# A gated delta-rule kernel whose main loop runs over four chunks instead of one

## The chip, the cores and the metric

One core of a Trainium2 chip runs the whole program. The metric is the device time of one execution, in microseconds (us).

## The reference

`x` has 8 sequences of 512 tokens and 256 columns. The reference adds half of a feed-forward block, then an attention block, then half of the same feed-forward block again:

```python
x = x + 0.5 * ffn(layernorm(x))          # silu(gate) * up, 256 -> 768 -> 256
x = x + attn(layernorm(x))
x = x + 0.5 * ffn(layernorm(x))
# attn, 16 heads of 128: q, k, v = silu(conv4(x @ W) + b); alpha, beta = sigmoid(...)
#   err = S k - v;  S = alpha * S - beta * err k^T;  o = S q      token by token
#   o = layernorm(o) * ln_w + ln_b, times sigmoid(x @ Wg);  then o @ Wo
```

## The kernel before

The recurrence is not run token by token. A sequence is cut into `NC` = 4 chunks of 128 tokens, and `U` = 4 heads are worked on together, so that there are `SEQ` = 32 pairs of head group and sequence and `STEPS` = 128 chunks. Chunk `t` is chunk c = `t % 4` of its pair. Between a first phase (the first feed-forward block, up to about 170 us) and a last one (the second block), the engines run over these chunks.

For one chunk the work is this. TensorE projects four tiles of tokens ahead for a later pair (`project(t, j, part)`, L3862: two matmuls of 512 columns a part, three parts a tile; j = 0 to 2 are tiles of k, q and v, j = 3 the gate). VectorE finishes each k, q or v tile with three taps of the convolution (`tap(t, j, d)`, L1949). VectorE makes the decays with one scan over 516 elements (`decays`, L1846), and `system` (L1855) and `mixing` (L1865) multiply the products of `gram_k` and `gram_q` with them. GpSimd rounds the system (`system16` L1352, `system_low` L1374) and makes the start of an inverse (`first_inverse` L1364), which a DMA transposes (`turn_base`). Six levels then double the inverted blocks: `level_a` (L3683) on TensorE, a masked copy on VectorE (L1876), `level_b` (L3695, L3697) on TensorE, a copy on ScalarE (L2861). The inverse solves for the update: `first_solution`, a copy on ScalarE, `check_solution` (L3754, L3756), `residual` on VectorE (L1886), `correction` (L3766), `corrected` on VectorE (L1893). `read` (L3792, L3793) makes the output rows, `update` and VectorE's `new_state` (L1905; a plain copy L1910 for c = 0) the next state. The rows are normed: `statistics` (L1918) and `aggregated` (L1926) on VectorE, `root` (L1417 to L1422) on GpSimd, `normed` (L2885) on ScalarE, `out_turned` (L3806) on TensorE, `affine` (L2895) on ScalarE, `gated` (L1449) on GpSimd, `high` and `low`, and `output` (L3829) on TensorE.

Some work does not exist for every chunk: c = 0 has no old state (no `state_k`, `scaled_k`, `scaled_q`, half a `read`), and c = 3 makes no new one (no `update`, `w_low`, `new_state`, no `turn_k`). The helpers return at once for these.

Every engine has its own in-order queue, and semaphores join them. The order of a queue is written out by hand in three stretches: chunks of the start, a loop `for s in range(9, STEPS - 14): step(s)` of 105 turns, and chunks of the end. The body `step(s)` is the same for every c. VectorE's step s takes the scan of chunk s-1 and the `residual` to `new_state` of chunk s-3, which is the chunk whose `check_solution` to `update` TensorE issues in its step s-1. PSUM banks set many waits: one bank (`SUM`) holds in turn the first solution, the correction, the state update and the output product, so `output` of the chunk before waits for `new_state`; the tiles of `project` share two banks, so part 0 of j = 0 waits for the last tap of j = 2 of the chunk before, and j = 2 waits for the taps of j = 0.

Of the kernel before, what the change touches and what calls it, by code (L numbers as in the profile page):

```python
# [978 lines left out]
def attention_phase(ctx, nc, y_out, stream, z16, kit, mem, bank, first, scratch, w):  # L979
# [136 lines left out]
    def _(sp):  # L1116
# [192 lines left out]
        load_cum(STEPS - 2)
        turn_base(STEPS - 1)  # L1310
        load_cum(STEPS - 1)
        load_scale()
# [7 lines left out]
    def _(pool):  # L1320
# [138 lines left out]
        def step(s):  # L1459
            gated(s - 4)  # L1460
            system16(s - 1)
            query_low(s - 1)
            first_inverse(s - 1)
            scaled_k(s - 2)
            w_low(s - 3)
            low(s - 4)
            root(s - 3)
            strengths(s)
            key_low(s)
            scaled_q(s - 2)  # L1470
            system_low(s - 1)
# [44 lines left out]

        strengths(0)
        first_low(5, 0)
# [20 lines left out]
        first_low(7, 3)  # L1539
        first_low(7, 4)  # L1540
# [68 lines left out]
        strengths(7)
        scaled_q(5)  # L1610
        system_low(6)
        query_low(7)
        gated(4)
        system16(7)
        scaled_k(6)
        first_inverse(7)
        low(4)
        w_low(5)
        root(5)
        key_low(8)  # L1620
        strengths(8)
        system_low(7)
        scaled_q(6)
        for s in range(9, STEPS - 14):
            step(s)
        gated(STEPS - 18)
        system16(STEPS - 15)
        low(STEPS - 18)
        first_inverse(STEPS - 15)
        query_low(STEPS - 15)  # L1630
        system_low(STEPS - 15)
        root(STEPS - 17)
# [24 lines left out]
        scaled_q(STEPS - 14)
        key_low(STEPS - 12)
        gated(STEPS - 15)
        strengths(STEPS - 11)  # L1660
        system16(STEPS - 12)
        query_low(STEPS - 12)
        first_inverse(STEPS - 12)
        w_low(STEPS - 14)
        root(STEPS - 14)
        low(STEPS - 15)
        key_low(STEPS - 11)
        scaled_k(STEPS - 13)
        query_low(STEPS - 11)
# [163 lines left out]
    def _(dve):  # L1833
# [460 lines left out]
        for s in range(9, STEPS - 14):  # L2294
            step(s)
# [2671 lines left out]
```

## Time and profile before

| | us |
|---|---|
| median of 3 runs | 2302.4 (2299.89 to 2302.8) |
| the profiled execution: its time | 2302.48 |
| its span, first to last instruction | 2300.8 |
| busy: PE (matmul) | 2205.1 (96%) |
| busy: DVE (VectorE) | 2078.8 (90%) |
| busy: ACT (ScalarE) | 1998.2 (87%) |
| busy: POOL (GpSimd) | 1987.5 (86%) |

The 1.7 us between span and time lie around the program. Matmuls overlap in the array, so PE's busy time counts their pipelined ends as well. The granted clock of TensorE was 0.996 over the span. PEld is the loading of weights, which runs beside the matmuls. An instruction on DVE, ACT or POOL can begin a little before its predecessor has ended when it depends on nothing that is late.

### The profile page before, as it was taken

The page shows a single profiled execution, that of the slowest core. Times are in us where ns is not written, and L with a number is a line of the kernel's source. Part 1 is how long each engine was busy: PE and PEld are TensorE (multiplying, and loading weights), DVE is VectorE, ACT ScalarE, POOL GpSimd, SP SyncE. Part 2 cuts the span into 40 slices and gives each one's busy share as a digit, 9 for nine tenths or more (in the row PEclk, how much of TensorE's full clock was granted, in tenths as well). Part 3 has the DMA queues.
Part 4 walks back from the last instruction along what each step waited for, and adds up shares of the span by engine and source line. Part 5 has one row for each costly group of instructions (what it writes and reads, how often), then busy time and mean ns, then how long its engine had stood idle before and what let it go on. Part 6 is the DMA issues. An engine that isn't in the chain of part 4 may idle for free.

```text
span 2300.8 us, 66128 instructions
## 1 busy us (share of the span) xinstructions
PE 2205.1 (96%) x25008; PEld 1650.6 (72%) x25008; DVE 2078.8 (90%) x4475; ACT 1998.2 (87%) x4084; POOL 1987.5 (86%) x2095
## 2 busy tenths in 40 slices
PE   4999899999999999999999999999999999999999
PEld 2555677777777777777777777777777777777765
DVE  8888999999999999999999999999999999998644
ACT  3886898999999999999999999999999998899765
POOL 4874798999999999999999999999999999898775
PEclk9999999999999999999999999999999999999999
DMA  5342222222232222222322222223322232232101
GB/s 139 123 154 70 51 54 51 56 55 52 66 83 56 64 52 55 56 49 57 80 63 66 57 52 57 53 54 75 69 64 56 51 78 57 53 54 48 27 29 47
DMA packets 243867, 145.68 MB, mean 63 GB/s; under 512 B 192480, under 2 KB 204768, under 8 KB 243424
## 3 DMA queue, kind: packets, MB, share of 16 engines
q1 hardware_dynamic: 243552, 141.45, 26.2%
q8 instruction: 201, 3.29, 0.6%
q14 instruction: 114, 0.93, 0.1%
HBM read 85.69 MB, written 13.77 MB: 43 GB/s over the span
## 4 chain that ended last, share of the span: by engine, by line
PE 61%; DVE 13%; issue 4%; ACT 3%; POOL 1%; DMA 1%; SPq 0%; DVEq 0%; POOLq 0%; ACTq 0%
PE bank L3862 19%; PE bank L3829 6%; PE bank L3793 5%; PE bank L3792 4%; PE bank L3722 4%; PE bank L3930 3%; DVE a_bn L1918 3%; DVE a_prod L1846 3%; PE bank L3683 3%; DVE k_narrow L1905 3%; PE bank L3697 3%; PE bank L3806 2%; PE bank L3695 2%; ACT k_narrow L2885 2%; PE bank L3968 2%
## 5 line engine op out<-in xcount | busy, mean ns | idle before, releaser
L1949 DVE SCALAR_TENSOR_TENSOR k_rows<-bank,k_prm,k_rows 128x509 f32<-128x509 f32 (+2 forms) x1152 | 840.7, 739 | 12.0 <-ACT k_rows L2749 5.9
L3862 PE MATMUL bank<-k_z,k_kqv 128*128 128x512 f16 x2304 | 612.9, 379 | 14.3 <-DVE k_rows L1949 13.8
L2861 ACT ACTIVATE k_wide<-bank 128x512 f16<-128x512 f32 x640 | 382.7, 599 | 70.3 <-PE bank L3697 55.8
L1876 DVE TENSOR_TENSOR k_y<-bank,k_masks 128x256 f16<-128x256 f32 x768 | 319.6, 418 | 37.3 <-PE bank L3683 30.5
L2749 ACT ACTIVATE k_rows<-bank,k_prm 128x512 f32<-128x512 f32 x384 | 298.8, 779 | 46.0 <-PE bank L3862 45.4
L1449 POOL TENSOR_TENSOR k_narrow<-k_narrow,k_rows 128x512 f32<-128x512 f32 x128 | 237.6, 1856 | 40.2 <-ACT k_narrow L2895 35.9
L3697 PE MATMUL bank<-k_wide,k_y 128*128 128x64 f16 x3072 | 270.9, 193 | 0.8 <-DVE k_y L1876 0.8
L3862 PEld LDWEIGHTS bank<-k_z,k_kqv 128*128 128x128 f16 x2304 | 185.3, 98 | 118.8 <-DVE k_rows L1949 17.2
L2759 ACT ACTIVATE k_rows<-k_rows 128x512 f32<-128x512 f32 x384 | 241.0, 631 | 9.5 <-DVE k_rows L1949 9.5
L3683 PEld LDWEIGHTS bank<-k_wide 128*128 128x128 f16 x3072 | 165.7, 98 | 116.0 <-ACT k_wide L2861 58.2
L3695 PE MATMUL bank<-k_y,k_wide 128*128 128x64 f16 x2560 | 236.6, 193 | 4.2 <-DVE k_y L1876 1.5
L3695 PEld LDWEIGHTS bank<-k_y,k_wide 128*128 128x128 f16 x2560 | 191.0, 98 | 55.3 <-DVE k_y L1876 27.0
L3697 PEld LDWEIGHTS bank<-k_wide,k_y 128*128 128x128 f16 x3072 | 206.6, 98 | 29.2 <-DVE k_y L1876 2.3
L3683 PE MATMUL bank<-k_wide 128*128 128x64 f16 x3072 | 214.0, 193 | 11.5 <-ACT k_wide L2861 10.2
L3862 PE MATMUL bank<-k_z,k_gate 128*128 128x512 f16 x768 | 208.9, 380 | 0.8 <-DVE k_rows L1949 0.7
L1846 DVE TENSOR_TENSOR_SCAN a_prod<-a_decay,k_diag 128x516 f32<-128x516 f32 x128 | 200.3, 1565 | 0.1
L1352 POOL TENSOR_TENSOR k_wide<-k_solve,k_ident 128x512 f16<-128x512 f32 x128 | 162.9, 1273 | 41.8 <-DVE k_solve L1855 41.2
L3829 PE MATMUL bank<-k_wo,k_solve 128*128 128x256 f16 x1536 | 188.3, 272 | 11.1 <-DVE k_narrow L1905 10.0
L2885 ACT ACTIVATE k_narrow<-bank,a_shift,a_rstd 128x128 f32<-128x128 f32 x512 | 192.5, 462 | 1.9 <-POOL a_shift L1422 1.7
L3793 PE MATMUL bank<-k_solve,k_wide 128*128 128x128 f32 x1024 | 184.9, 277 | 0.0
L3829 PEld LDWEIGHTS bank<-k_wo,k_solve 128*128 128x128 f16 x1536 | 141.4, 97 | 34.7 <-issue 16.0
L1430 POOL TENSOR_TENSOR a_k<-k_rows,a_k 128x512 f16<-128x512 f32 x128 | 149.8, 1170 | 12.2 <-ACT a_k L2795 12.2
(173 smaller groups left out, 6613.4 us busy)
## 6 DMA issues: line engine op xcount, KB each, us to landing
a_decay<-decay_rows SPq DMA_DIRECT2D x128, 258.0 KB, 3.5
k_solve<-cumulative_rows SPq DMA_DIRECT2D x96, 258.0 KB, 3.5
weight_pairs<-k_wide SPq DMA_DIRECT2D x15, 512.0 KB, 3.0
k_kqv<-weight_pairs SPq DMA_DIRECT2D x9, 512.0 KB, 4.6
stream<-in_L_attn_x SPq DMA_DIRECT2D x8, 512.0 KB, 7.7
out<-stream SPq DMA_DIRECT2D x7, 512.0 KB, 2.9
k_rows<-in_L_attn_Wk SPq DMA_DIRECT2D x4, 512.0 KB, 4.6
k_rows<-in_L_attn_Wq SPq DMA_DIRECT2D x4, 512.0 KB, 4.9
```

Source lines behind the costliest of these rows:

```text
L1846: nc.vector.tensor_tensor_scan(prod[:, :], decay[:, :], diag[:, :, :].rearrange("p u x -> p (u x)"), 0.0, ALU.mult, ALU.add).then_inc(m["d ...
L1876: nc.vector.tensor_tensor(even(y16[:, j], mb), bank[LEV[par]][:, 0:U * C // 2].rearrange("p (u b m) -> p u b m", u=U, m=mb), masks[:, j].r ...
L1949: nc.vector.scalar_tensor_tensor(out=dst[:, d:S], in0=bank[PJ[j % 2]][:, 0:S - d], scalar=prm[:, i, U * (n // B) + u, TAPS - 1 - d:TAPS - ...
L2749: nc.scalar.activation((kb, qb, vb)[i][:, n % 2, u], bank[PJ[j % 2]][:, :], ACT.Identity, bias=prm[:, i, h, TAPS:], scale=prm[:, i, h, TAP ...
L2759: nc.scalar.activation(dst, dst, ACT.Silu).then_inc(m[f"act_silu{j}"], 1)
L2861: nc.scalar.activation(both, bank[LEV[par]][:, :].rearrange("p (two b m) -> p two b m", two=2, m=mb), ACT.Copy).then_inc(m[f"act_lev{par}" ...
L3683: mm = pe.matmul(at_half(LEV[par], 0, u), am16[:, par, u], halves(t16[par][:, u], mb, 0), start=True, stop=True)
L3695: pe.matmul(at_half(LEV[par], 0, u), tt16[par][:, u], halves(y16[:, j, u], mb, 0), start=True, stop=True)
L3697: mm = pe.matmul(at_half(LEV[par], half, u), y16[:, j, u], halves(tt16[par][:, u], mb, 1), start=True, stop=True)
L3793: mm = pe.matmul(units(OUT)[:, u], mix[:, t % 2, u], wv[:, u], start=not c, stop=True)
L3829: mm = pe.matmul(bank[SUM][:, 0:H], o[:, u], wo16[:, wh, u], start=(u == 0 and wh == 0 and o is oh), stop=(u == U - 1 and wh == 1))
L3862: mm = pe.matmul(bank[PJ[j % 2]][:, :], wt, z16[:, zh, k, cols], start=(x == 0), stop=(x == 5))
```

## The change

The body of the loop becomes `step(n)` with `s = NC * n`. It issues four chunks' work in one written order, and the loop runs `for n in range(3, SEQ - 4)`, 25 turns. The order is no longer the same for the four chunks. Chunks that the loop no longer covers are written out at its two ends, and the orders of the written stretches at the start and the end are also other ones on all five queues (SP, which issues the DMAs, among them). No instruction is added or taken away, no operand, buffer or wait condition is changed. "Part 0" to "part 3" below are the four quarters of the new body, each beginning with its `decays` on DVE, its `gated` on POOL and its `out_turned` on PE. Below are the bodies of SP, POOL, DVE and PE; ScalarE's is rearranged in the same way.

SP:

```diff
-def step(s):
+def step(n):
+  s = NC * n
   turn_k(s + 2)
-  load_cum(s + 1)
+  load_decay(s + 3)
   turn_base(s + 2)
-  load_decay(s + 3)
+  load_cum(s + 2)
+  load_decay(s + 4)
   load_pairs(s)
   load_last(s)
+  load_pairs(s + 1)
+  load_last(s + 1)
+  turn_base(s + 3)
+  load_decay(s + 5)
+  turn_k(s + 4)
+  load_cum(s + 3)
+  turn_base(s + 4)
+  load_cum(s + 5)
+  turn_k(s + 5)
+  turn_base(s + 5)
+  load_decay(s + 6)
+  load_pairs(s + 2)
+  load_last(s + 2)
+  load_pairs(s + 3)
+  load_last(s + 3)
```

POOL:

```diff
-def step(s):
+def step(n):
+  s = NC * n
   gated(s - 4)
   system16(s - 1)
   query_low(s - 1)
   first_inverse(s - 1)
+  low(s - 4)
+  w_low(s - 3)
   scaled_k(s - 2)
-  w_low(s - 3)
-  low(s - 4)
   root(s - 3)
+  scaled_q(s - 2)
+  system_low(s - 1)
   strengths(s)
   key_low(s)
-  scaled_q(s - 2)
-  system_low(s - 1)
+  gated(s - 3)
+  system16(s)
+  query_low(s)
+  first_inverse(s)
+  scaled_k(s - 1)
+  w_low(s - 2)
+  low(s - 3)
+  root(s - 2)
+  strengths(s + 1)
+  query_low(s + 1)
+  system_low(s)
+  key_low(s + 1)
+  scaled_q(s - 1)
+  gated(s - 2)
+  system16(s + 1)
+  first_inverse(s + 1)
+  system_low(s + 1)
+  low(s - 2)
+  root(s - 1)
+  key_low(s + 2)
+  strengths(s + 2)
+  scaled_k(s + 1)
+  gated(s - 1)
+  query_low(s + 2)
+  system16(s + 2)
+  first_inverse(s + 2)
+  w_low(s)
+  low(s - 1)
+  root(s)
+  scaled_q(s + 1)
+  strengths(s + 3)
+  system_low(s + 2)
+  key_low(s + 3)
```

DVE:

```diff
-def step(s):
+def step(n):
+  s = NC * n
   decays(s - 1)
-  tap(s + 1, 2, 3)
   system(s - 1)
   residual(s - 3)
   level(s - 2, 2)
   corrected(s - 3)
   tap(s + 2, 0, 1)
   tap(s + 2, 0, 2)
+  tap(s + 2, 0, 3)
   level(s - 2, 3)
-  tap(s + 2, 0, 3)
   statistics(s - 3)
   tap(s + 2, 1, 1)
   aggregated(s - 3)
   mixing(s - 1)
   level(s - 2, 4)
   new_state(s - 3)
+  level(s - 1, 0)
   tap(s + 2, 1, 2)
-  level(s - 1, 0)
   tap(s + 2, 2, 1)
   tap(s + 2, 1, 3)
   level(s - 2, 5)
-  output(s - 4)
   tap(s + 2, 2, 2)
   level(s - 1, 1)
+  output(s - 4)
+  tap(s + 2, 2, 3)
+  decays(s)
+  system(s)
+  residual(s - 2)
+  level(s - 1, 2)
+  corrected(s - 2)
+  tap(s + 3, 0, 1)
+  tap(s + 3, 0, 2)
+  tap(s + 3, 0, 3)
+  level(s - 1, 3)
+  statistics(s - 2)
+  tap(s + 3, 1, 1)
+  mixing(s)
+  aggregated(s - 2)
+  level(s - 1, 4)
+  new_state(s - 2)
+  level(s, 0)
+  tap(s + 3, 1, 2)
+  tap(s + 3, 1, 3)
+  tap(s + 3, 2, 1)
+  level(s - 1, 5)
+  tap(s + 3, 2, 2)
+  output(s - 3)
+  tap(s + 3, 2, 3)
+  level(s, 1)
+  decays(s + 1)
+  system(s + 1)
+  residual(s - 1)
+  level(s, 2)
+  corrected(s - 1)
+  tap(s + 4, 0, 1)
+  tap(s + 4, 0, 2)
+  level(s, 3)
+  tap(s + 4, 0, 3)
+  tap(s + 4, 1, 1)
+  statistics(s - 1)
+  aggregated(s - 1)
+  tap(s + 4, 1, 2)
+  level(s, 4)
+  tap(s + 4, 1, 3)
+  mixing(s + 1)
+  level(s + 1, 0)
+  tap(s + 4, 2, 1)
+  level(s, 5)
+  output(s - 2)
+  tap(s + 4, 2, 2)
+  level(s + 1, 1)
+  decays(s + 2)
+  tap(s + 4, 2, 3)
+  system(s + 2)
+  residual(s)
+  level(s + 1, 2)
+  corrected(s)
+  tap(s + 5, 0, 1)
+  tap(s + 5, 0, 2)
+  level(s + 1, 3)
+  tap(s + 5, 0, 3)
+  statistics(s)
+  aggregated(s)
+  tap(s + 5, 1, 1)
+  level(s + 1, 4)
+  new_state(s)
+  tap(s + 5, 1, 2)
+  level(s + 2, 0)
+  tap(s + 5, 1, 3)
+  mixing(s + 2)
+  tap(s + 5, 2, 1)
+  level(s + 1, 5)
+  output(s - 1)
+  tap(s + 5, 2, 2)
+  level(s + 2, 1)
+  tap(s + 5, 2, 3)
```

PE:

```diff
-def step(s):
-  state_k(s - 2)
+def step(n):
+  s = NC * n
   out_turned(s - 3)
   level_b(s - 2, 5)
   level_a(s - 1, 1)
   project(s + 2, 3, 0)
   project(s + 2, 3, 1)
+  project(s + 2, 3, 2)
+  first_solution(s - 2)
   level_b(s - 1, 1)
-  first_solution(s - 2)
   gram_k(s)
-  project(s + 2, 3, 2)
   check_solution(s - 2)
+  level_a(s - 1, 2)
   project(s + 3, 0, 0)
   project(s + 3, 0, 1)
-  level_a(s - 1, 2)
   project(s + 3, 0, 2)
   correction(s - 2)
   project(s + 3, 1, 0)
   level_b(s - 1, 2)
   project(s + 3, 1, 1)
+  read(s - 2, 0, U // 2)
   project(s + 3, 1, 2)
   level_a(s - 1, 3)
-  read(s - 2, 0, U // 2)
   read(s - 2, U // 2, U)
+  project(s + 3, 2, 0)
   level_b(s - 1, 3)
   gram_q(s)
-  project(s + 3, 2, 0)
   project(s + 3, 2, 1)
   level_a(s - 1, 4)
   update(s - 2)
+  level_a(s, 0)
   project(s + 3, 2, 2)
+  level_b(s - 1, 4)
   v_turned(s - 1)
-  level_b(s - 1, 4)
-  level_a(s, 0)
   output(s - 3)
   level_a(s - 1, 5)
   level_b(s, 0)
+  state_k(s - 1)
+  out_turned(s - 2)
+  level_b(s - 1, 5)
+  level_a(s, 1)
+  project(s + 3, 3, 0)
+  project(s + 3, 3, 1)
+  project(s + 3, 3, 2)
+  first_solution(s - 1)
+  level_b(s, 1)
+  gram_k(s + 1)
+  check_solution(s - 1)
+  level_a(s, 2)
+  project(s + 4, 0, 0)
+  project(s + 4, 0, 1)
+  project(s + 4, 0, 2)
+  correction(s - 1)
+  level_b(s, 2)
+  project(s + 4, 1, 0)
+  project(s + 4, 1, 1)
+  project(s + 4, 1, 2)
+  level_a(s, 3)
+  read(s - 1, 0, U // 2)
+  read(s - 1, U // 2, U)
+  level_b(s, 3)
+  gram_q(s + 1)
+  project(s + 4, 2, 0)
+  project(s + 4, 2, 1)
+  level_a(s, 4)
+  project(s + 4, 2, 2)
+  v_turned(s)
+  level_b(s, 4)
+  level_a(s + 1, 0)
+  output(s - 2)
+  level_a(s, 5)
+  level_b(s + 1, 0)
+  project(s + 4, 3, 0)
+  level_b(s, 5)
+  out_turned(s - 1)
+  level_a(s + 1, 1)
+  project(s + 4, 3, 1)
+  project(s + 4, 3, 2)
+  first_solution(s)
+  level_b(s + 1, 1)
+  gram_k(s + 2)
+  check_solution(s)
+  level_a(s + 1, 2)
+  project(s + 5, 0, 0)
+  project(s + 5, 0, 1)
+  project(s + 5, 0, 2)
+  correction(s)
+  level_b(s + 1, 2)
+  project(s + 5, 1, 0)
+  project(s + 5, 1, 1)
+  project(s + 5, 1, 2)
+  read(s, 0, U // 2)
+  level_a(s + 1, 3)
+  read(s, U // 2, U)
+  v_turned(s + 1)
+  level_b(s + 1, 3)
+  gram_q(s + 2)
+  project(s + 5, 2, 0)
+  level_a(s + 1, 4)
+  update(s)
+  project(s + 5, 2, 1)
+  level_b(s + 1, 4)
+  level_a(s + 2, 0)
+  project(s + 5, 2, 2)
+  state_k(s + 1)
+  level_b(s + 2, 0)
+  level_a(s + 1, 5)
+  output(s - 1)
+  out_turned(s)
+  level_b(s + 1, 5)
+  level_a(s + 2, 1)
+  project(s + 5, 3, 0)
+  project(s + 5, 3, 1)
+  project(s + 5, 3, 2)
+  first_solution(s + 1)
+  level_b(s + 2, 1)
+  gram_k(s + 3)
+  check_solution(s + 1)
+  project(s + 6, 0, 0)
+  project(s + 6, 0, 1)
+  project(s + 6, 0, 2)
+  level_a(s + 2, 2)
+  correction(s + 1)
+  project(s + 6, 1, 0)
+  project(s + 6, 1, 1)
+  level_b(s + 2, 2)
+  read(s + 1, 0, U // 2)
+  level_a(s + 2, 3)
+  project(s + 6, 1, 2)
+  read(s + 1, U // 2, U)
+  project(s + 6, 2, 0)
+  level_b(s + 2, 3)
+  gram_q(s + 3)
+  project(s + 6, 2, 1)
+  level_a(s + 2, 4)
+  update(s + 1)
+  project(s + 6, 2, 2)
+  level_b(s + 2, 4)
+  v_turned(s + 2)
+  level_a(s + 3, 0)
+  output(s)
+  level_b(s + 3, 0)
+  level_a(s + 2, 5)
+  state_k(s + 2)
...
```

All five loops:

```diff
-for s in range(9, STEPS - 14):
-    step(s)
+for n in range(3, SEQ - 4):
+    step(n)
```

## Rows read from the trace of the kernel before

**Rows 1.** Busy time by stretch: one period of four chunks.

```profile
core 0: us, PE busy (x) PEld busy (x) DVE busy (x) ACT busy (x) POOL busy (x), PEclk, DMA share, GB/s
1005.34:1065.56 60.22, 59.10 (x726) 45.91 (x724) 57.28 (x127) 55.66 (x117) 55.48 (x58) 1.00 0.23 54
```

**Rows 2.** DVE in order of time: scans of chunks 12 and 112 (start us, us).

```profile
402.92 1.53 DVE L1846 TENSOR_TENSOR_SCAN a_prod<-a_decay,k_diag 128x516 f32<-128x516 f32 x1
...
1908.66 1.53 DVE L1846 TENSOR_TENSOR_SCAN a_prod<-a_decay,k_diag 128x516 f32<-128x516 f32 x1
```

**Rows 3.** Groups by line on DVE in that period (busy us, mean ns | idle before).

```profile
L1876 DVE TENSOR_TENSOR k_y<-bank,k_masks 128x256 f16<-128x256 f32 x25 | 10.4, 418 | 0.9 <-PE bank L3683 0.7
L1846 DVE TENSOR_TENSOR_SCAN a_prod<-a_decay,k_diag 128x516 f32<-128x516 f32 x5 | 7.9, 1581 | 0.0
L1918 DVE BATCH_NORM_STATS2 a_bn<-bank 128x6 f32<-128x128 f32 x16 | 3.6, 284 | 1.0 <-PE bank L3793 1.0
L1893 DVE TENSOR_TENSOR k_solve<-k_solve,bank 128x512 f32<-128x512 f16 x4 | 2.8, 689 | 0.9 <-PE bank L3766 0.9
```

**Rows 4.** PE in order of time (idle before, and its releaser, in brackets).

```profile
1016.93 1.47 PE L3829 MATMUL bank<-k_wo,k_solve 128*128 128x256 f16 x12 [0.17 <-DVE k_narrow L1905]
...
1030.57 0.60 PE L3712 MATMUL bank<-k_ident,k_rows 128*128 128x128 f32 x4
1031.24 0.20 PE L3695 MATMUL bank<-k_y,k_wide 128*128 128x64 f16 x1
...
1033.25 0.19 PE L3697 MATMUL bank<-k_wide,k_y 128*128 128x64 f16 x1
1033.74 0.44 PE L3806 MATMUL bank<-k_ident,k_narrow 128*128 128x128 f32 x2 [0.30 <-ACT k_narrow L2885]
...
1045.43 0.28 PE L3683 MATMUL bank<-k_wide 128*128 128x64 f16 x4
1045.75 0.38 PE L3829 MATMUL bank<-k_wo,k_solve 128*128 128x256 f16 x2
...
1051.88 0.22 PE L3756 MATMUL bank<-k_solve,k_wide 128*128 128x128 f16 x1
1052.44 0.39 PE L3862 MATMUL bank<-k_z,k_kqv 128*128 128x512 f16 x1 [0.35 <-DVE k_rows L1949]
```

**Rows 5.** DVE in order of time: pairs of taps, scans and what follows them.

```profile
1002.26 1.39 DVE L1949 SCALAR_TENSOR_TENSOR k_rows<-bank,k_prm,k_rows 128x511 f32<-128x511 f32 x2
...
1010.17 1.53 DVE L1949 SCALAR_TENSOR_TENSOR k_rows<-bank,k_prm,k_rows 128x511 f32<-128x511 f32 x2
...
1035.11 1.28 DVE L1846 TENSOR_TENSOR_SCAN a_prod<-a_decay,k_diag 128x516 f32<-128x516 f32 x1
1036.32 0.72 DVE L1949 SCALAR_TENSOR_TENSOR k_rows<-bank,k_prm,k_rows 128x509 f32<-128x509 f32 x1
...
1049.60 2.14 DVE L1846 TENSOR_TENSOR_SCAN a_prod<-a_decay,k_diag 128x516 f32<-128x516 f32 x1
...
1924.75 1.22 DVE L1846 TENSOR_TENSOR_SCAN a_prod<-a_decay,k_diag 128x516 f32<-128x516 f32 x1
1926.06 0.69 DVE L1855 TENSOR_TENSOR k_solve<-bank,a_prod 128x512 f32<-128x512 f32 x1
```

**Rows 6.** POOL in order of time, beside the scans at 1035.11 and 1049.60.

```profile
1034.15 1.16 POOL L1374 TENSOR_TENSOR k_wide<-k_solve,k_wide 128x512 f16<-128x512 f32 x1
...
1049.49 1.17 POOL L1374 TENSOR_TENSOR k_wide<-k_solve,k_wide 128x512 f16<-128x512 f32 x1
1050.61 2.20 POOL L1449 TENSOR_TENSOR k_narrow<-k_narrow,k_rows 128x512 f32<-128x512 f32 x1
```

**Rows 7.** DMA issues by tile (count, size, median us from issue to landing).

```profile
k_kqv<-weight_pairs SPq DMA_DIRECT2D x9, 512.0 KB, 4.6
```

**Rows 8.** Busy time by stretch, columns as in rows 1, at the loop's two ends.

```profile
340.10:402.90 62.80, 59.35 (x719) 45.55 (x717) 57.56 (x126) 55.17 (x117) 53.98 (x57) 1.00 0.26 54
...
2092.00:2138.90 46.90, 40.79 (x530) 33.57 (x530) 37.02 (x85) 40.52 (x88) 42.05 (x48) 1.00 0.28 55
```

More of the change, by code:

```diff
@@ new lines, in _ @@
+        level(7, 2)
+        system(8)
+        residual(6)
+        level(7, 3)
+        corrected(6)
+        tap(11, 0, 1)
+        tap(11, 0, 2)
+        tap(11, 0, 3)
+        level(7, 4)
+        statistics(6)
+        aggregated(6)
+        tap(11, 1, 1)
+        tap(11, 1, 2)
+        level(8, 0)
+        tap(11, 1, 3)
+        new_state(6)
+        level(7, 5)
+        tap(11, 2, 1)
+        tap(11, 2, 2)
+        level(8, 1)
+        mixing(8)
+        output(5)
+        tap(11, 2, 3)
@@ new lines, in _ @@
+        decays(9)
+        level(8, 2)
+        residual(7)
+        system(9)
+        corrected(7)
+        tap(12, 0, 1)
+        level(8, 3)
+        tap(12, 0, 2)
+        tap(12, 0, 3)
+        statistics(7)
+        level(8, 4)
+        aggregated(7)
+        mixing(9)
+        tap(12, 1, 1)
+        tap(12, 1, 2)
+        level(8, 5)
+        level(9, 0)
+        output(6)
+        tap(12, 1, 3)
+        tap(12, 2, 1)
+        level(9, 1)
+        residual(8)
+        tap(12, 2, 2)
+        corrected(8)
@@ new lines, in _ @@
+        for n in range(3, SEQ - 4):
+            step(n)
+        decays(STEPS - 17)
+        system(STEPS - 17)
+        residual(STEPS - 19)
+        level(STEPS - 18, 2)
+        corrected(STEPS - 19)
+        tap(STEPS - 14, 0, 1)
+        tap(STEPS - 14, 0, 2)
+        tap(STEPS - 14, 0, 3)
+        level(STEPS - 18, 3)
+        statistics(STEPS - 19)
+        aggregated(STEPS - 19)
+        tap(STEPS - 14, 1, 1)
+        level(STEPS - 18, 4)
+        new_state(STEPS - 19)
+        tap(STEPS - 14, 1, 2)
@@ L4158, in _ @@
-        read(1, 0, U // 2)
-        level_a(2, 3)
-        read(1, U // 2, U)
-        level_b(2, 3)
         project(6, 1, 0)
@@ L4346, in _ @@
[L4346 to L4354 removed]
+        level_a(7, 5)
+        level_b(8, 0)
+        project(11, 3, 0)
+        project(11, 3, 1)
+        level_a(8, 1)
+        state_k(7)
+        level_b(7, 5)
+        output(5)
+        level_b(8, 1)
+        out_turned(6)
+        project(11, 3, 2)
+        first_solution(7)
@@ new lines, in _ @@
+        project(12, 2, 2)
+        level_a(9, 0)
+        level_a(8, 5)
+        output(6)
+        level_b(8, 5)
+        level_b(9, 0)
+        first_solution(8)
+        level_a(9, 1)
+        project(12, 3, 0)
+        check_solution(8)
+        project(12, 3, 1)
+        project(12, 3, 2)
+        correction(8)
+        out_turned(7)
+        v_turned(9)
+        level_b(9, 1)
+        read(8, 0, U // 2)
+        read(8, U // 2, U)
+        gram_k(10)
+        project(13, 0, 0)
+        project(13, 0, 1)
```

2778 lines of the change are left out of this document (1622 added, 1156 removed).

## The prediction

> **What bounds the kernel now.** I read the busy time by stretch first. From the scan of a c = 0 chunk to the next such scan the loop takes 60.22 us, with PE busy 59.10, DVE 57.28, ACT 55.66 and POOL 55.48 [rows 1]. All four are nearly full, so the loop has several bounds at once. It is also strictly periodic: from the scan of chunk 12 to that of chunk 112 it is 1505.74 us, 25 periods of 60.23 [rows 2]. The new loop also makes 25 turns of four chunks, so whatever a period gains or loses counts 25 times; the rest is the written-out ends.
>
> In the chain of waits PE holds 61% of the span and DVE 13%; ACT and POOL hold next to nothing. So I read PE in order of time and asked where one group starts later than the pace of the instructions before it allows [rows 4]. There are four such places that the order could mend:
> a) `out_turned` after the last `level_b`, 1033.25 to 1033.74. The `level_b` products there begin 0.03 apart, so 0.46 is a hold-up; it ended with ACT's `normed`.
> b) `level_b` after `v_turned`, 1030.57 to 1031.24. The four transposes need 0.44 at 0.11 each, so 0.23 is a hold-up, for the mask copy on DVE.
> c) `project` after `check_solution`, 1051.88 to 1052.44, 0.50 beyond the pace of 0.06. It waits for the last tap of the chunk before, which stands behind a scan of 2.14.
> d) `output` after `level_a`, 1045.43 to 1045.75, 0.20 beyond the 0.12 of four small products, for the c = 0 state copy.
> These sum to 1.39 us a period. A fifth, `output` at 1016.93 behind `new_state`, stands in the c = 1 and c = 2 chunks.
>
> On DVE the idle time of a period is 60.22 - 57.28 = 2.94 us [rows 1]. Almost all of it is three waits for PE: `statistics` for `read` (1.0), `corrected` for `correction` (0.9), and a level copy for `level_a` (0.7 of 0.9) [rows 3]. So DVE and PE wait for one another in turn, through `residual`, `correction`, `corrected`, `read`, `statistics`, `new_state` and `output`.
>
> **What the change does to PE.** Nothing is added, so only positions matter.
>
> For (a) the new PE order puts a project part and `level_b(s, 5)` ahead of `out_turned(s - 1)`: the part, two 512-column matmuls, takes at least the 0.39 of one of them, and the four products 0.12 at 0.03 each [rows 4], together 0.51 against 0.46. Moreover `aggregated` comes straight after `statistics` there, so `root` and `normed` start sooner. I count the whole 0.46.
>
> For (b) DVE has `tap(s + 4, 1, 1)` ahead of `statistics` and `mixing` behind the level, so that the copy for level 4 comes earlier by the wait for `read`. I count 0.23. For (c) the tap now stands ahead of `decays` in three quarters of four, the late one among them: 0.50. For (d) `state_k`, `level_b`, a project part and `level_a` come between `update` and `output`, over 1 us of work: 0.20.
>
> For c = 1 and c = 2 I follow the chain from `correction` to `output`. `corrected`, three taps, a level copy, `statistics`, a tap, `aggregated`, `mixing`, a level copy, `new_state` are still all there in parts 0 and 1 of DVE, and `read` still has all its work ahead of `statistics`, now with project parts in between. So the hold-up of `output` remains, 0.17 idle and as much again in lost overlap; I count nothing.
>
> PE alone would thus allow 60.22 - 1.39 = 58.8 us.
>
> **What it does to DVE.** Here the new order costs something. An instruction that depends on its direct predecessor loses the overlap. Two taps of different tiles take 1.39 together, two of one tile 1.53 [rows 5]: 0.14 by these rows, 0.12 by the pitch within longer groups; I take 0.13. Before, one such pair stands in each step (d = 1, 2). Now 01-02-03 stand together in two parts and 12-13 in one: three more pairs, 0.4. `aggregated` stands directly behind `statistics` in two parts; priced like the taps that is 0.26. `system` stands directly behind `decays` in three parts; where the trace has that pair the scan of 1.22 begins at 1924.75 and `system` at 1926.06, 0.09 after its end, while a tap begins 0.07 before the end of the scan at 1035.11 [rows 5], so 0.16 each, 0.48. Together DVE gets 1.1 us longer a period. From below the cost is nothing, if all of it falls into time in which DVE would wait for PE anyhow.
>
> Against this stands idle time that goes. In the c = 3 chunk a tap fills the wait of `statistics` (one of three, 0.33). `level_a(s - 1, 2)` stands ahead of the project parts, so the level copies' 0.9 goes, though `corrected` behind it still waits for `correction`, which three project parts hold back; I leave it 0.26 in each chunk, 1.05 in all, hardly more than the 0.9 of now. Idle falls by 0.33 + 0.9 - 0.15 = 1.1, and some six waits less give back 0.08 of overlap each (1.39 against twice the 0.74 of a tap), 0.5. So DVE's period is 60.22 + 1.1 - 1.1 - 0.5 = 59.7.
>
> PE allows 58.8, DVE 59.7 and the longer one decides, except that DVE's added gaps partly fall into its waits. I take **59.5**, near DVE's end: a gain of 0.7 a period, 25 x 0.7 = 17.5 us. The bounds are 58.2 (1.39 and the hold-ups of `output` as well, from below) and 62.1 (the scan, under the next heading).
>
> **The scan and GpSimd.** The scan's time varies with what POOL runs. At 1035.11 it overlaps `system_low` (1034.15 + 1.16) for 0.20 and takes 1.28; at 1049.60 it overlaps it (1049.49 + 1.17) for 1.06 and takes 2.14 [rows 5, 6]. Both are 1.08 plus the overlap: the scan stands still until POOL's instruction has ended. `gated`, which starts at 1050.61 within that scan, takes 2.20, where neighbours of its size take 1.16 [rows 6]; it in turn waits for the scan. The Trainium skill has this as a rule (SBUF — State Buffer, "Who interferes with whom"): a DVE instruction with two SBUF inputs contends with a GpSimd instruction that reads SBUF, the one that started first keeps the shared ports for its whole length, and the order of issue, not the operation, decides who blocks; the trace agrees. The scans take 1.58 on average [rows 3], so the four lose 4 x 0.5 = 2.0 us. In the new order POOL has `system_low` further from the scans, and `key_low`, `scaled_q` or `gated` there. I cannot place them to 0.3 us, so I leave the 2.0, half a GpSimd instruction each; the bounds are 0 and 4 x 1.16 = 4.6, which is 2.0 less or 2.6 more a period.
>
> **The other queues.** ACT has 4.6 us of slack a period and its copies keep their order within a level; nothing, as long as that slack covers it. SP asks for the next group's weight pairs up to two chunks later; a landing takes 4.6 us [rows 7] and a chunk 15, and this happens three times in all: nothing, at worst 3 x 4.6 = 14 us. `turn_base` and the decay loads keep more than half a chunk. The start and end are re-ordered too. The first turn takes 62.80 against 60.23, and in 2092 to 2139 PE is idle for 6.1 of 46.9 us [rows 8]; from both sides -10 to +6 us, I take -3, about the 2.6 of the first turn.
>
> **Sum.** The profiled execution has 2302.48, which the median of the runs, 2302.4, equals. 2302.5 - 17.5 - 3 = **2282 us**.
>
> **The rivals.**
> 1. PE sets the pace (chance 0.26). The DVE gaps fall into its waits. For it: PE is the busiest engine and holds the chain; against it: DVE's 1.1 us added. 58.8 or a little less: 2302.5 - 25 x 1.5 - 3 = 2262 (2245 to 2270).
> 2. DVE hands all of it back (0.18). Period 60.0 to 60.4, 2294 to 2304. For it: three waits on DVE remain in PE's order, and a dependent pair costs in every turn.
> 3. The scan is held (0.14), the slower side. In parts 0 and 1 of POOL `gated` follows `key_low` or `scaled_q` with no `system_low` between, so it is ready sooner; if it begins just ahead of the scan, the scan stands for up to 1.16 and `system`, now directly behind it, with it. It decides where the four scans lose over 2.7 instead of 2.0, for then the 0.7 is gone; at 3.5, three scans held for 1.06 and one for a third of that, the period is 61.0: 2302.5 + 25 x 0.8 - 3 = 2319. The profile has one scan held so, the one at 1049.60.
> 4. My forecast, 2270 to 2294: 0.42.
>
> **How the numbers follow.** The likeliest case gives 2282. From 2250 to 2306 it holds 8 in 10: rivals 1 and 2 nearly whole, and no more of rival 3 than its edge, since all scans held at once (62.1) is unlikely. A change of 0.2%, 4.6 us, is about what a measurement of this kernel can tell from none. Faster: the forecast, rival 1 and a quarter of rival 2, 0.72. Same: the rest of rival 2 less a little, 0.12. Slower: 0.16.
>
> **What would show it.** Scans four chunks apart should stand near 59.5. `out_turned`, `level_b` after `v_turned` and `project` after `check_solution` should start without an idle note in the second to fourth quarter; `output` behind `new_state` should keep its note in two chunks. On DVE `system` should begin 0.09 after the scan's end, and idle before `statistics` should fall to two waits. A mean scan over 1.75 us would speak for rival 3, and PE idle under 0.4 a period for rival 1. I am wrong altogether if a wait that I took as free appears: `level_a` for a transposed base, `first_solution` for `output` on DVE, or POOL's `strengths` ahead of a scan.

## The result, and the profile after

The kernel became slower: 2352.66 us median (2350.68 to 2356.58, 4 runs) against 2301.14 us (2299.16 to 2302.8) of the kernel before on the same chip, ratio 1.0226 [1.0209, 1.0244]. The forecast of 2282 us and its range, 2250 to 2306, both missed; rival 3, on the slower side, had 2319.

The busy time by stretch, of the kernel after: first one ordinary turn of four chunks, then its four quarters from scan to scan, then a turn in which the group of weights changes. A turn is counted here from one c = 0 scan to the next, so its first quarter is part 1 of the body.

```profile
core 0: us, PE busy (x) PEld busy (x) DVE busy (x) ACT busy (x) POOL busy (x), PEclk, DMA share, GB/s
1280.50:1341.48 60.98, 58.97 (x728) 45.98 (x726) 57.45 (x126) 55.42 (x116) 55.05 (x58) 1.00 0.24 54
1280.50:1297.70 17.20, 15.29 (x187) 11.88 (x185) 15.59 (x34) 15.05 (x32) 13.68 (x15) 1.00 0.27 55
1297.70:1311.08 13.38, 13.38 (x169) 10.39 (x167) 12.83 (x29) 12.78 (x27) 12.91 (x14) 1.00 0.39 82
1311.08:1325.90 14.82, 14.82 (x187) 11.43 (x185) 14.44 (x32) 14.32 (x32) 13.29 (x15) 1.00 0.15 39
1325.90:1341.48 15.58, 15.47 (x193) 12.28 (x191) 14.59 (x34) 13.26 (x28) 15.17 (x17) 1.00 0.16 43
1150.99:1219.57 68.58, 61.56 (x728) 47.52 (x726) 57.42 (x126) 55.67 (x116) 55.14 (x57) 0.95 0.30 63
```

Read the first column after the stretch and then PE's. The ordinary turn is 60.98 against 60.22 [rows 1], but three quarters leave PE nothing or 0.11 idle. The whole loss of such a turn is in the first quarter, the one that begins with the c = 0 scan: 1.91 of its 17.20 us PE is idle. Before, the quarters were 15.43, 14.34, 14.49 and 15.96: the first lost 1.77, the second and the fourth gained 0.96 and 0.38, and the third lost 0.33. A turn with a change of weights takes 63 or 68 us; there are three such changes, each over two turns. From the scan of chunk 12 (405.16) to that of chunk 112 (1961.82) it is 1556.66 us against 1505.74 [rows 2], 50.9 more. Outside this stretch the start is 2.2 longer and the end 4.5 shorter, -2.2 together where -3 was forecast.

**The first quarter.** DVE, POOL, SP's queue and PE of the kernel after, each in order of time around 1280 (start, length; idle before and its releaser in brackets):

```profile
1279.85 0.73 DVE L2074 SCALAR_TENSOR_TENSOR k_rows<-bank,k_prm,k_rows 128x509 f32<-128x509 f32 x1
1280.50 2.33 DVE L1971 TENSOR_TENSOR_SCAN a_prod<-a_decay,k_diag 128x516 f32<-128x516 f32 x1
1282.92 0.69 DVE L1980 TENSOR_TENSOR k_solve<-bank,a_prod 128x512 f32<-128x512 f32 x1
...
1291.93 1.12 DVE L2030 SCALAR_TENSOR_TENSOR k_narrow<-k_narrow,a_last,bank 128x128 f32<-128x128 f32 x4 [0.99 <-PE bank L4281]
```

```profile
1280.47 1.27 POOL L1483 TENSOR_TENSOR k_narrow<-k_narrow,k_rows 128x512 f32<-128x512 f32 x1 [0.24 <-ACT k_narrow L3211]
1283.69 1.27 POOL L1386 TENSOR_TENSOR k_wide<-k_solve,k_ident 128x512 f16<-128x512 f32 x1 [1.95 <-DVE k_solve L1980]
...
1288.62 1.19 POOL L1422 TENSOR_TENSOR k_narrow<-k_rows,k_solve 128x512 f32<-128x512 f32 x1 [1.41 <-DMA k_solve<-cumulative_rows]
```

```profile
1270.84 1.19 SPq L1158 DMA_TRANSPOSE k_wide<-k_wide  x1
1282.86 0.32 SPq L1127 DMA_DIRECT2D a_decay<-decay_rows  x1
1283.29 1.23 SPq L1148 DMA_TRANSPOSE a_kt<-a_k  x1
1284.62 0.52 SPq L1138 DMA_DIRECT2D k_solve<-cumulative_rows  x1
```

```profile
1284.27 0.40 PE L4270 MATMUL bank<-k_solve,k_wide 128*128 128x128 f16 x4 [0.85 <-DVE k_solve L2011]
...
1291.06 0.22 PE L4279 MATMUL bank<-k_wide,a_kt 128*128 128x128 f16 x1 [1.01 <-POOL k_wide L1445]
```

Two things happen at once. `gated` (POOL L1483) begins 0.03 us ahead of the scan, and the scan lasts until 1.09 after `gated` has ended: 2.33 instead of 1.22. `system`, directly behind it, comes at 1282.92, and PE's `correction` waits 0.85. Second, SP issues nothing between its transpose of 1270.84 and 1282.86, 0.03 after the scan's end, because `load_decay(s + 5)` needs the one decay buffer that this scan reads; behind it in the queue is `load_cum(s + 3)`, so the row lands late, POOL's `scaled_k` waits 1.41 for it, and through `w_low` PE's `update` waits 1.01.

**The change of weights.** SP's queue, then the page's two groups of PE's idle time that end with a DMA, for the whole kernel:

```profile
1135.05 5.40 SPq L1180 DMA_DIRECT2D k_kqv<-weight_pairs  x2
1140.55 1.24 SPq L1158 DMA_TRANSPOSE k_wide<-k_wide  x1
...
1176.23 1.27 SPq L1180 DMA_DIRECT2D k_kqv<-weight_pairs  x1
1181.07 0.33 SPq L1180 DMA_DIRECT2D k_gate<-weight_pairs  x1
```

```profile
L4366 PE MATMUL bank<-k_z,k_gate 128*128 128x512 f16 x768 | 199.3, 385 | 18.5 <-DMA k_gate<-weight_pairs 15.0
L4187 PE MATMUL bank<-k_wide 128*128 128x64 f16 x3072 | 214.4, 193 | 10.9 <-DMA k_wide<-k_wide 7.3
```

Each pair's load stands in the queue directly behind another's, and a second one goes out only when the first has landed, 4.8 later. So the gate's weights are asked for at 1181.07, when PE's projections already wait for them; three such waits make the 15.0. In the kernel before, the four loads of this change went out 13 to 18 us apart. A base transpose stands behind the second load, at 1140.55; `level_a`'s waits for transposes are 7.3 in the whole kernel, where before they were 1.0.

The wait costs more than its own length. PE at the end of this one, then stretches of 2 us around it (columns as above):

```profile
1185.20 1.04 PE L4366 MATMUL bank<-k_z,k_gate 128*128 128x512 f16 x2 [4.64 <-DMA k_gate<-weight_pairs]
```

```profile
1180.00:1182.00 2.00, 0.56 (x14) 0.43 (x12) 1.42 (x4) 0.81 (x3) 1.65 (x2) 1.00 0.13 48
...
1186.00:1188.00 2.00, 2.00 (x15) 1.57 (x14) 0.39 (x2) 1.47 (x3) 0.00 (x0) 0.50 0.00 0
...
1190.00:1192.00 2.00, 2.00 (x31) 1.59 (x29) 1.17 (x2) 2.00 (x5) 1.76 (x3) 1.00 0.39 132
```

PE does nothing from 1180.56 to 1185.20. In this gap its granted clock falls from 1.00 to 0.50 (1.2 instead of 2.4 GHz), and the first products behind it run at 0.50 until shortly before 1190. The other two changes show the same. PE is busy 184.0 us in the three slow turns together, and 177.3 in the same three turns of the run `pairs` below, where the clock stays at 1.00: 6.7 us for the clock.

### The profile page after: what moved, and what is told of

Its sections match the earlier page's. It is cut to its first block and busy times, and to the rows that moved or that the text cites. A ratio compares the mean times of both kernels' runs of the same rounds, so it can differ in the third digit from the quotient of the medians.

```text
span 2349.5 us, 66128 instructions
## 1 busy us (share of the span) xinstructions
PE 2214.1 (94%) x25008; PEld 1657.0 (71%) x25008; DVE 2079.9 (89%) x4475; ACT 1994.6 (85%) x4084; POOL 1979.5 (84%) x2095
## 5 line engine op out<-in xcount | busy, mean ns | idle before, releaser
L2074 DVE SCALAR_TENSOR_TENSOR k_rows<-bank,k_prm,k_rows 128x510 f32<-128x510 f32 (+2 forms) x1152 | 841.7, 739 | 22.9 <-ACT k_rows L3065 13.8
L1483 POOL TENSOR_TENSOR k_narrow<-k_narrow,k_rows 128x512 f32<-128x512 f32 x128 | 200.8, 1569 | 57.0 <-ACT k_narrow L3211 55.7
L4187 PEld LDWEIGHTS bank<-k_wide 128*128 128x128 f16 x3072 | 170.9, 98 | 77.9 <-ACT k_wide L3177 18.6
L4366 PE MATMUL bank<-k_z,k_gate 128*128 128x512 f16 x768 | 199.3, 385 | 18.5 <-DMA k_gate<-weight_pairs 15.0
```

What stands on the lines that cost most here:

```text
L1483: nc.gpsimd.tensor_tensor(oa[:, :, :], oa[:, :, :], gb[:, n % 2, :, c * C:(c + 1) * C], ALU.mult).then_inc(m["pool_og"], 1)
L2074: nc.vector.scalar_tensor_tensor(out=dst[:, d:S], in0=bank[PJ[j % 2]][:, 0:S - d], scalar=prm[:, i, U * (n // B) + u, TAPS - 1 - d:TAPS - ...
L4187: mm = pe.matmul(at_half(LEV[par], 0, u), am16[:, par, u], halves(t16[par][:, u], mb, 0), start=True, stop=True)
L4366: mm = pe.matmul(bank[PJ[j % 2]][:, :], wt, z16[:, zh, k, cols], start=(x == 0), stop=(x == 5))
```

## The experiments

Three losses were under test: pair loads, row load, held scan. Theory A says that they are separate and add up; theory B, in different forms, that one of them stands for the others. The kernel before took 2299.78 beside `pairs`, `cum`, `scan` and `sp_after`, 2301.8 beside `all3`, `scan_cum`, `gated_late` and `tap_first`, 2301.26 beside `all3_taps` and `all3_again`, and 2301.94 beside `pairs_cum` and `pairs_cum_gated`; it was 2301.14 beside the kernel after.

**The pair loads (`pairs`).** The kernel after with SP's pair loads apart and earlier:

```diff
-    load_pairs(s + 1); load_last(s + 1); turn_base(s + 3)
+    turn_base(s + 3); load_pairs(s + 1); load_last(s + 1)
...
-    turn_base(s + 4); load_cum(s + 5); turn_k(s + 5); turn_base(s + 5)
-    load_decay(s + 6)
-    load_pairs(s + 2); load_last(s + 2); load_pairs(s + 3); load_last(s + 3)
+    turn_base(s + 4); load_pairs(s + 2); load_cum(s + 5); turn_k(s + 5)
+    load_pairs(s + 3); turn_base(s + 5); load_decay(s + 6)
+    load_last(s + 2); load_last(s + 3)
```

> After the change, with four calls of SP's body moved: the weight pairs of k stay, those of q come behind the third quarter's base transpose, those of v ahead of the load for scaled_k of chunk s+5, those of the gate ahead of the last base transpose. Theory A (the three group switches cost what SP's late pair loads cost): the two slow turns of each switch, 63.3 and 68.4 us, fall to the 61.0 of the others, 3 x 9.8 = 29 us off, 2324 us. Rival B (the compute queues' order is slower by itself and the pair loads only fill waiting time): under 8 us off, 2345 us or more.

2327.26 us (2325.16 to 2331.53), 1.0118 [1.0103, 1.0133]: 25.4 less than after. The turns with a change of weights fall to 61.0 to 62.5, and the page's gate group has no DMA among its releasers any more. The waits of `level_a` fall from 7.3 to 4.7. With the gate's 15.0 and the 6.7 of the clock that traces 24.3 of the 25.4.

```profile
L4366 PE MATMUL bank<-k_z,k_gate 128*128 128x512 f16 x768 | 194.8, 379 | 3.5 <-DVE k_rows L2074 3.4
```

**The row load (`cum`).** The kernel after with one issue moved on SP:

```diff
     turn_base(s + 3)
+    load_cum(s + 3)
     load_decay(s + 5)
     turn_k(s + 4)
-    load_cum(s + 3)
```

> After the change, with load_cum(s + 3) on SP ahead of load_decay(s + 5) instead of behind it and turn_k(s + 4). Theory A (SP stands still for the scan of the c = 0 chunk while scaled_k of the c = 3-side chunk needs the rows queued behind it): GpSimd's wait of 1.4 us before scaled_k and the 1.0 us of update and new_state behind it go, about 0.9 a turn, 20 to 23 us off, 2330 us. Rival B (the scan that gated holds sets that quarter's length): the wait on GpSimd goes, the quarter stays at 17.2, 2350 us.

2327.16 us (2321.31 to 2330.2), 1.0112 [1.0095, 1.0129]: 25.5 less. The first quarter falls from 17.2 to 16.13 in most turns, while its scan stays at 2.33. POOL's waits for the row show the cause for the whole kernel, first after, then in `cum` (us in total, times, longest); before they were 1.6.

```profile
POOL k_narrow L1422 <- DMA k_solve<-cumulative_rows: 37.8, 25, 2.5
```

```profile
POOL k_narrow L1422 <- DMA k_solve<-cumulative_rows: 0.8, 1, 0.8
```

SP's own waits for the scan, first after, then before:

```profile
SPq L1127 <- DVE a_prod L1971: 449.1, 86, 11.3
```

```profile
SPq L1127 <- DVE a_prod L1846: 70.4, 10, 10.1
```

Before, `load_decay` stood so late in the queue that it met a finished scan in all but 10 cases; after, SP waited for a scan 86 times, with other loads behind. In `cum` it still waits 85 times, 232.4 us in all, so the harm is not SP's wait but the row load that stood behind it.

**The scan, from DVE's side (`scan`).** The kernel after, where part 0 of DVE meets part 1:

```diff
-    tap(s + 2, 2, 3)
     decays(s)
+    tap(s + 2, 2, 3)
     system(s)
```

> After the change, with decays(s) on DVE ahead of tap(s + 2, 2, 3) again, so that the scan of the c = 0 chunk starts 0.65 us earlier and gated, which began 0.03 us ahead of it, is not ready. Theory A: that scan falls from 2.33 to under 1.5 us, GpSimd's gated rises to 1.8 or more, the quarter of 17.2 loses 1 us for the scan and up to 0.8 more since SP's load behind it is earlier too: 25 to 40 us off, 2312 to 2328 us. Rival B (the load of scaled_k's rows alone sets the quarter): the scan is shorter, but under 8 us are won, 2345 us.

2326.28 us (2321.91 to 2327.47), 1.0108 [1.0093, 1.0123]: 26.4 less. The scan starts ahead of `gated` and takes 1.47 instead of 2.33 in most turns; `gated` takes 1.91 where it took 1.27. The edit also lets SP's queue go on earlier, so it doesn't price the scan alone.

**SP's order alone (`sp_after`).** The kernel before with SP's whole queue from the kernel after, the other four as they were.

> The kernel before with the whole SP queue of the kernel after, the four compute queues as before. Theory A (SP's order alone does much of the harm): the gate projection waits for its pairs at three switches, 15 to 30 us slower than before, 2317 to 2332 us; scaled_k's rows come in time, since the scan there is 1.5 us and not 2.3. Rival B (the harm is in the compute queues): within 5 us of before.

2380.89 us (2376.45 to 2381.19), 1.0342 [1.0325, 1.036], worse than either theory had. From chunk 12 to chunk 112 it takes 1558.29, 52.6 more than before. That is near the 50.9 of the whole change, but not the same loss: beside the old order of DVE and POOL the c = 1 scan is held, 2.12 instead of 1.42. POOL's waits for the row are 41.0 us in 29 times, where theory A had the rows in time, and the gate's three waits are 13.5. So SP's order is dear with either set of compute queues, and this run doesn't say how much of the 50.9 is SP's. The rest is the start, which takes 15.8 longer, and the end, 10.0; why SP's written-out start and end don't suit the old order of the others was not taken apart.

**All three (`all3`, `all3_again`).** The kernel after with the three edits together.

> The three edits of the runs pairs, cum and scan together in the kernel after. Theory A (three separate losses): their 25 us each add up, 2352 - 76 = 2276 us, 1% faster than before; ordinary turns near 58.7 us, no slow turns at the group switches. Rival B (scan and cum shorten the same stretch, since the scan's end releases both the system and the row load): only two of the three add, 2300 us, no difference from before.

> The kernel of all3 once more, on the chip of all3_taps, to compare with: 2281 us, within 3 us.

2280.89 us (2280.57 to 2282.44), 0.9907 [0.9892, 0.9922], and 2280.9 (2279.86 to 2283.58), 0.9913 [0.9899, 0.9926]. It beats both kernels. The losses nearly add: 25.4 + 25.5 + 26.4 = 77.3 apart, 71.8 together. When each run is set against the kernel before that ran beside it, they are 24.0 + 24.1 + 25.0 = 73.2 apart and 72.4 together. One ordinary turn and its first quarter:

```profile
1297.95:1356.91 58.96, 58.73 (x726) 46.01 (x725) 56.17 (x127) 54.99 (x117) 55.73 (x58) 1.00 0.27 55
1297.95:1313.79 15.84, 15.72 (x191) 12.32 (x190) 15.15 (x35) 15.26 (x34) 14.96 (x16) 1.00 0.31 60
```

PE's idle time in a turn is 0.23, where it was 1.12 [rows 1]. Not every turn is so: in some the c = 3 scan takes 2.08 and the turn 60.3, and the mean from chunk 12 to chunk 112 is 59.45.

**Two of three (`scan_cum`, `pairs_cum`).** Without the edit of the pair loads, and without that of the scan.

> The edits of scan and cum together, the pair loads as in the kernel after. Theory A: the quarter after the c = 0 scan goes from 17.2 to about 15.4, ordinary turns near 58.7, the six turns at the switches stay 2 to 9 us longer: 2300 us. Rival B (they overlap): 2322 us.

> The changed kernel with both repairs of SP's order (pair loads and row loads) and DVE's order untouched: what the new orders of the other four queues give by themselves. A (three separate losses that add): 2352.7 - 25.4 - 25.5 = 2302, no change against the kernel before, c = 0 scans still 2.3 us long, ordinary turns near 60.0. B (SP was the only thing missed, and the scans cost what they cost before): 2282, ordinary turns near 59.3.

`scan_cum`: 2305.89 us (2300.2 to 2311.25), 1.0014 [1.0004, 1.0024]. `pairs_cum`: 2302.99 us (2299.61 to 2304.27), 1.0003 [0.9994, 1.0012]. The first is 5.9 above A's number and 16 below B's, the second is A's. So against `all3` the change's loss is 49.7 of SP (2352.66 - 2302.99) and 22.1 of the held scan once SP is mended (2302.99 - 2280.89); with SP mended, the other four orders give nothing until the scan is free.

`pairs_cum` also holds an experiment in itself. Two of its ordinary turns, by stretch, and then POOL and DVE in order of time where each of the two begins:

```profile
528.89:588.82 59.93, 58.84 (x728) 45.91 (x726) 57.21 (x126) 55.26 (x116) 55.10 (x58) 1.00 0.26 55
710.41:769.41 59.00, 58.77 (x728) 45.97 (x726) 56.10 (x127) 55.23 (x117) 56.14 (x58) 1.00 0.31 64
```

```profile
528.86 1.27 POOL L1483 TENSOR_TENSOR k_narrow<-k_narrow,k_rows 128x512 f32<-128x512 f32 x1 [0.26 <-ACT k_narrow L3211]
...
710.44 2.26 POOL L1483 TENSOR_TENSOR k_narrow<-k_narrow,k_rows 128x512 f32<-128x512 f32 x1 [0.31 <-ACT k_narrow L3211]
```

```profile
528.89 2.32 DVE L1971 TENSOR_TENSOR_SCAN a_prod<-a_decay,k_diag 128x516 f32<-128x516 f32 x1
...
710.41 1.22 DVE L1971 TENSOR_TENSOR_SCAN a_prod<-a_decay,k_diag 128x516 f32<-128x516 f32 x1
```

In the first, `gated` begins 0.03 ahead of the scan: it takes 1.27, the scan 2.32. In the second the scan begins 0.03 ahead: it takes 1.22 and `gated` 2.26. The turns differ by 0.93 us, and their first quarters by 0.92 (16.12 and 15.20). The free scan occurs in the three turns that follow a change of weights, which take 59.00, 58.99 and 59.56; nothing was edited between them and the others, so this is a comparison and not an experiment. This is what the rule in the Trainium skill (SBUF — State Buffer, "Who interferes with whom") says, that the order of issue decides who blocks; the trace agrees, with 2.32 and 1.22.

**The scan, from POOL's side (`gated_late`, `pairs_cum_gated`).** `gated` behind `system16`, on the kernel after and on `pairs_cum`:

```diff
-    gated(s - 3)
     system16(s)
+    gated(s - 3)
     query_low(s)
```

> The kernel after with gated(s - 3) on GpSimd behind system16(s) in the second quarter, DVE's and SP's orders untouched. Theory A (the port that the scan and gated share costs the 1.1 us, not DVE's order): GpSimd waits idle for the system, the c = 0 scan falls from 2.33 to 1.1 to 1.5 us, that quarter by 1 us or more, 20 us off, 2332 us. Rival B (system directly behind the scan on DVE is what costs): the scan's time falls, the quarter keeps 16.9 or more, under 8 us off.

> As pairs_cum, with gated behind system16 on GpSimd's queue in the c = 0 quarter and DVE's order untouched. A (the scan is held by gated, wherever it is mended): the 19.1 us that the same edit was worth alone, 2283 if pairs_cum gives 2302, c = 0 scans 1.22. B (moving the tap behind the scan gained by DVE's order, not by the port): as pairs_cum, 2295 or more.

`gated_late`: 2333.53 us (2330.44 to 2334.16), 1.0131 [1.0116, 1.0146], 19.1 less than after, as A had it. `pairs_cum_gated`: 2300.69 us (2296.91 to 2301.67), 0.9989 [0.998, 0.9998], 2.3 less than `pairs_cum`: here A fell, and the number is B's. The c = 0 scan takes 1.22 in both. B's reason doesn't hold, though: the three turns of `pairs_cum` with a free scan and the same DVE order take 59.0 to 59.6. The gain turns into another wait; POOL and PE in order of time, 3 to 9 us after the scan at 527.35:

```profile
530.67 1.27 POOL L1483 TENSOR_TENSOR k_narrow<-k_narrow,k_rows 128x512 f32<-128x512 f32 x1
...
535.29 1.15 POOL L1445 TENSOR_TENSOR k_wide<-k_wide 128x512 f16<-128x512 f32 x1
```

```profile
536.59 0.22 PE L4279 MATMUL bank<-k_wide,a_kt 128*128 128x128 f16 x1 [0.60 <-POOL k_wide L1445]
```

`gated` now stands in POOL's chain from `system16` to `w_low`, and PE's `update` waits 0.60 for it. PE's longest waits from 470 to 1900 us, in `pairs_cum` and then in `pairs_cum_gated`:

```profile
PE bank L4270 <- DVE k_solve L2011: 20.2, 25, 0.9
```

```profile
PE bank L4279 <- POOL k_wide L1445: 14.1, 24, 0.6
```

In `gated_late` the same 1.2 us fell into POOL's wait for the late row: `scaled_k`, which waited 1.41, starts there 0.04 after the instruction ahead of it. In `all3`, `gated` lies beside the scan, in time in which POOL waits for `system` anyhow. So freeing the scan is worth 22 us only where it doesn't put `gated` into that chain, and the `gated_late` run alone, which seemed to confirm A, had not shown this.

**The held scan in the kernel before (`tap_first`).** All 105 steps of the loop before:

```diff
-    decays(s - 1)
     tap(s + 1, 2, 3)
+    decays(s - 1)
     system(s - 1)
```

> The kernel before, with one pair of its DVE body exchanged: tap(s + 1, 2, 3) ahead of decays(s - 1) in all 105 steps, nothing else. Theory A (the scan 0.65 us later meets a gated that has already begun): in one or more quarters the scan is held for over 1 us, 2 us or more a period, 2330 us or more. Rival B (only the direct pair of scan and system costs): 0.16 us in each of 105 steps, 17 us, 2318 us. Rival C (the tap frees the projection that waits for it): faster, 2290 us.

2314.98 us (2314.61 to 2315.53), 1.0054 [1.0037, 1.007]; neither theory's number. The c = 2 scan is now held, 2.28 with `gated` 0.09 ahead of it, and its quarter goes from 14.49 to 15.45, but the c = 3 scan falls from 2.15 to 1.72 and gives back 0.44. The four scans sum to 6.49, against 6.39 before. The price of one held scan with `system` behind it, 0.96 a turn, is close to the 0.93 of `pairs_cum`; but the edit freed another scan, which neither theory had reckoned with.

**Direct pairs of taps (`all3_taps`).** `all3` with the three added pairs of taps of one tile pulled apart: in parts 0 and 1 of DVE by the level copy, in the third by the next tile's tap:

```diff
     tap(s + 2, 0, 2)
+    level(s - 2, 3)
     tap(s + 2, 0, 3)
-    level(s - 2, 3)
```

> The kernel of all3 with the three added direct pairs of taps of one tile taken apart again on DVE: the third tap of j = 0 behind the level copy in parts 0 and 1, the third tap of j = 1 behind the first of j = 2 in part 1. Theory A (with the three losses gone PE sets the pace, busy 58.7 of 59.0 us, and DVE's added gaps fall into its waits): within 4 us of all3, 2277 to 2285 us. Rival B (DVE's direct pairs still cost): 0.13 us each, 0.4 a turn, 10 us faster than all3, 2271 us.

2288.2 us (2285.52 to 2289.14), 0.9941 [0.9927, 0.9955]: 7.3 slower than `all3`. The ordinary turn is 59.33 instead of 58.97, and PE's projections wait 0.2 of it for the later taps. The edit makes taps later as well, so it doesn't price a pair by itself; but the pairs cost the kernel nothing that can be got back by this.

## Why the prediction was wrong, point by point

**The other queues: wrong, and the larger part.** The step reads: SP "asks for the next group's weight pairs up to two chunks later; a landing takes 4.6 us and a chunk 15 ... nothing, at worst 3 x 4.6 = 14". Measured: 25.4. The failure was to count one landing per change, where four loads go out in turn, each after the landing of the one before, and the gate's stands directly behind that of v; the gate's three waits alone are 15.0. PE's clock, which falls to 0.50 in each of them, adds 6.7, and `level_a`'s waits for transposes behind the loads add 2.6; the prediction had neither. "`turn_base` and the decay loads keep more than half a chunk" asked how long each load has, not what stands behind it. `load_decay(s + 5)` has time, but it blocks SP until the scan ends, and `load_cum(s + 3)`, which has none, stands two places behind. Measured: 25.5. The prediction doesn't name `load_cum`, and didn't follow SP's queue issue by issue.

**The scan and GpSimd: the total right, the place wrong.** "I leave the 2.0": the four scans of the ordinary turn after sum to 6.37 us against 6.39 before, so what is lost is the same (2.0 by the prediction's 1.08 a scan, 1.5 by the 1.22 of a scan alone [rows 5]). The mean over the kernel is 1.54, far under the 1.75 that was to speak for rival 3. But before, half of the loss lay in the c = 3 scan of 2.14 and the rest was spread; after, 1.25 of the 2.0 stand in one c = 0 scan of 2.33 with `system` directly behind. That is the mechanism of rival 3, which named `gated` beginning just ahead of the scan and `system` behind it, with the wrong condition: not how much the four lose together, but whether one is lost where PE waits. Price: 22.1 us with SP mended, so 0.9 a turn.

**PE's four hold-ups: right.** PE in order of time, after (the places of [rows 4]):

```profile
1299.36 0.22 PE L4260 MATMUL bank<-k_solve,k_wide 128*128 128x128 f16 x1
1299.42 0.28 PE L4187 MATMUL bank<-k_wide 128*128 128x64 f16 x4
1299.53 1.46 PE L4366 MATMUL bank<-k_z,k_kqv 128*128 128x512 f16 x6
...
1306.88 0.60 PE L4216 MATMUL bank<-k_ident,k_rows 128*128 128x128 f32 x4
1307.32 0.19 PE L4199 MATMUL bank<-k_y,k_wide 128*128 128x64 f16 x1
...
1309.83 0.29 PE L4201 MATMUL bank<-k_wide,k_y 128*128 128x64 f16 x4
1309.96 0.64 PE L4310 MATMUL bank<-k_ident,k_narrow 128*128 128x128 f32 x4
...
1322.17 0.28 PE L4187 MATMUL bank<-k_wide 128*128 128x64 f16 x4
1322.29 1.47 PE L4333 MATMUL bank<-k_wo,k_solve 128*128 128x256 f16 x12
...
1336.27 0.28 PE L4187 MATMUL bank<-k_wide 128*128 128x64 f16 x4
1336.65 1.47 PE L4333 MATMUL bank<-k_wo,k_solve 128*128 128x256 f16 x12
```

`project` follows the check and a level without a gap (c), `level_b` starts 0.44 after `v_turned`, its own pace (b), `out_turned` 0.13 after four products (a), and the c = 0 `output` 0.12 after four (d). The `output` behind `new_state`, at 1336.65, is still 0.26 late, as the text had it. The 58.8 that PE allows stands beside turns of 58.96 in `all3` and 59.00 in `pairs_cum`.

**DVE's ledger: too dear.** It had +1.1 for direct pairs and -0.5 for overlap given back, so 57.9 busy, and with 1.8 idle 59.7 a turn. In `all3` DVE is busy 56.17; that is the 57.28 of [rows 1] less the 1.1 that its scans (5.3 together) no longer lose, so nothing of the net 0.6 shows. It is idle 2.79, not 1.8, and 1.7 of that is waiting for PE. `system` does begin 0.09 after the scan's end (1282.92 against 1282.83), but `all3_taps` shows that pulling the pairs of taps apart gains nothing. The waits for `statistics` went further than a third, from 1.0 to 0.3 after and to nothing in `all3`; `corrected` kept its 0.9, as forecast, and the level copies, whose 0.9 was to go, kept 0.6. Where the scan is free it is PE that sets the pace, as rival 1 had it, with 0.23 idle a turn.

**The sum.** The mean turn of `all3`, 59.45, and its 2280.9 us are next to the forecast's 59.5 and 2282. That is luck in part: the ordinary turn is PE's 58.96, and turns with a held c = 3 scan (60.3 to 60.5), among others, bring the mean up. The ends are luck too: the turn of 62.80 that was to give 2.6 gave 1.5, the start as a whole is longer, and the end made up for it. Nor does it make the forecast right: it priced this kernel as if SP's order and the place of the stalled scan were free, and they are worth 71.8 us.

## What to carry to other kernels

For an in-order queue, don't ask of a moved load whether it has time; ask of each entry what it waits for and which load without slack stands behind it. Loads that go out in turn are priced by their number, the last one's landing counted from the first one's issue, and by the clock that TensorE loses in the wait. Where two instructions can block one another, a conserved total says nothing: find which of them stands in front of the bounding engine's next operand, and move the pair apart by more than the tens of nanoseconds that decide who starts.

## What was not expected of the hardware

A lead of 0.03 us decides 1.1 us: with `gated` at 528.86 and the scan at 528.89 the scan takes 2.32, with the scan at 710.41 and `gated` at 710.44 it is `gated` that takes 2.26 and the scan 1.22. In one kernel, `pairs_cum`, both orders occur in turns of the same code, and these two turns take 59.93 and 59.00. On SP's queue a transpose holds the queue 1.2 us in the rows above where a plain load of rows holds it 0.3 to 0.5. TensorE's granted clock falls to 0.50 within a wait of 4.64 us for one load, and three such waits cost 6.7 us beyond their own length.
